# An attention unit's value product placed one moment later in TensorE's program

**Trace summary.** The page is one execution under the profiler, slowest core; times in us unless marked ns, Lnnn a source line. Parts: engine busy times, 40 slices in busy tenths (PEclk is TensorE's granted clock), DMA queues, the critical chain, the costliest instruction groups (busy, mean ns, idle before and its releaser), DMA issues.

```text
span 1008.5 us, 20247 instructions
## 1 busy us (share of the span) xinstructions
PE 861.0 (85%) x7356; PEld 649.9 (64%) x7356; DVE 656.5 (65%) x1203; ACT 586.5 (58%) x853; POOL 355.0 (35%) x629
## 2 busy tenths in 40 slices
PE   4678999889899867888851599999999999999990
PEld 2233333433333436777741499999999999999990
DVE  3776655778544645777747677667676766757633
ACT  1357787466778425777631367565665756666543
POOL 2555433454422222333210504443434344343321
PEclk9899999999999988999985599999999999999995
DMA  9321231222200100000006466757666575776416
GB/s 279 64 43 37 38 44 32 44 38 51 45 17 17 32 16 2 2 22 22 22 2 234 164 213 187 238 167 234 199 209 223 177 233 178 233 204 194 146 22 177
DMA packets 87735, 113.41 MB, mean 112 GB/s; under 512 B 57963, under 2 KB 77112, under 8 KB 78840
## 3 DMA queue, kind: packets, MB, share of 16 engines
q1 hardware_dynamic: 78840, 100.52, 32.6%
q0 software_dynamic: 8832, 12.06, 6.5%
HBM read 87.53 MB, written 12.45 MB: 99 GB/s over the span
## 4 chain that ended last, share of the span: by engine, by line
PE 70%; DVE 11%; ACT 9%; issue 5%; DMA 4%; POOL 1%; SPq 1%; DVEq 0%; ACTq 0%; POOLq 0%
PE PS L1642 13%; PE PS L1644 13%; PE PS L1643 13%; PE PS L1466 6%; PE PS L1376 5%; PE PS L1443 4%; ACT PF L661 3%; PE PS L1437 2%; ACT CPT L683 2%; PE PS L1515 2%; PE PS L1538 2%; DVE CLG L1066 2%; PE PS L1550 2%; PE PS L1396 2%; PE PS L1339 2%
## 5 line engine op out<-in xcount | busy, mean ns | idle before, releaser
L661 ACT ACTIVATE PF<-PS 128x1024 f32<-128x1024 f32 x190 | 185.5, 1024 | 62.3 <-PE PS L1443 62.0
L1642 PE MATMUL PS<-XH,WH 128*128 128x256 f32 x736 | 212.5, 289 | 1.7 <-DVE XL L1264 1.4
L1644 PE MATMUL PS<-XH,WL 128*128 128x256 f32 x736 | 210.3, 286 | 0.0
L1643 PE MATMUL PS<-XL,WH 128*128 128x256 f32 x736 | 210.3, 286 | 0.0
L1260 DVE TENSOR_TENSOR WL<-RAWW,WH 128x2048 fp32r<-128x2048 f32 x69 | 157.8, 2288 | 28.3 <-ACT WH L767 28.3
L1642 PEld LDWEIGHTS PS<-XH,WH 128*128 128x128 f32 x736 | 143.1, 194 | 2.3 <-DVE XL L1264 1.8
L1643 PEld LDWEIGHTS PS<-XL,WH 128*128 128x128 f32 x736 | 143.3, 195 | 0.0
L1644 PEld LDWEIGHTS PS<-XH,WL 128*128 128x128 f32 x736 | 143.1, 194 | 0.0
L767 ACT CAST WH<-RAWW 128x2048 fp32r<-128x2048 f32 x69 | 131.4, 1904 | 16.4 <-DMA RAWW<-in_experts 16.4
L613 POOL DMA_INDIRECT YA<-EO,NOW x46 | 90.8, 1975 | 131.0 <-DMA YA<-EO,NOW 70.8
L778 ACT ACTIVATE SG<-PS 128x512 f32<-128x512 f32 x92 | 55.2, 599 | 117.6 <-PE PS L1644 116.7
(11 more groups left out here) (205 smaller groups left out, 1478.3 us busy)
## 6 DMA issues: line engine op xcount, KB each, us to landing
RAWW<-in_experts SPq DMA_DIRECT2D x69, 1024.0 KB, 5.0
XD<-X SPq DMA_DIRECT2D x4, 512.0 KB, 2.9
YA<-X SPq DMA_DIRECT2D x4, 512.0 KB, 5.3
X<-YA SPq DMA_DIRECT2D x8, 256.0 KB, 4.5
out<-X SPq DMA_DIRECT2D x8, 256.0 KB, 2.1
X<-in_x SPq DMA_DIRECT2D x1, 1024.0 KB, 7.8
hide<-in_hides SPq DMA_DIRECT2D x1, 800.0 KB, 6.4
X<-in_x SPq DMA_DIRECT2D x1, 768.0 KB, 8.2
```

Source lines behind the costliest of these rows:

```text
L661: act.activation(PF[:, n % GSLOTS], ps_s[:, n % GBANKS].rearrange("p e n -> p (e n)"), ACT.Exp, scale=SCALE).then_inc(s_gexp, 1)
L1642: pe.matmul(into, hs, hm, start=start, stop=False, skip_group_check=True)
L1643: pe.matmul(into, hs, lm, start=False, stop=False, skip_group_check=True)
L1644: return pe.matmul(into, ls, hm, start=False, stop=stop, skip_group_check=True)
```

**Timings so far.**

| | before |
|---|---|
| median of 3 runs, us | 1011.19 (1010.97 to 1013.88) |
| profiled execution's own time, us | 1010.34 |
| its span in the trace, us | 1008.5 |
| TensorE busy, us | 861.0 (85%) |
| VectorE busy, us | 656.5 (65%) |
| ScalarE busy, us | 586.5 (58%) |
| TensorE busy from 100 to 150 us | 48.43 of 50 |
| TensorE busy from 200 to 250 us | 45.69 of 50 |
| TensorE busy from 300 to 350 us | 46.52 of 50 |

**Task.**

```python
x = hidden                                    # 4 rows of 512 in name; here 2 x 1024 tokens, 16 heads of 16, 4 key heads
x = x + global_latent_attn(rmsnorm(x, norm1_w), ...)   # mask: causal
x = x + local_gqa_attn(rmsnorm(x, norm2_w), ...)       # mask: 0 <= i - j < 64
def sdpa(q, k, v, mask):
    scores = jnp.where(mask, einsum('bhqd,bhkd->bhqk', q, k) / sqrt(HD), -1e30)
    return einsum('bhqk,bhkd->bhqd', softmax(scores), v)
x = _layernorm(x0 + x)
x = _layernorm(x + xattn(x, ctx, ctx, mask, ...))
x = _layernorm(x + ffn(x, router_w, gate_w, up_w, down_w))
```

**Modification.** The value product of a unit leaves the moment of its last half and stands in the next one, at the head of TensorE's program for that moment, ahead of its scores. TILE_END, from which the places of `turn_out`, `turn` and `normalise_heads` are counted, moves by one moment as well, and one more empty moment stands at the end of the list.

```diff
-MOMENTS += [(LAST_STEP + 1, None, None)] * 3
+MOMENTS += [(LAST_STEP + 1, None, None)] * 4
...
-TILE_END = {HALF_MOMENT[LAST_HALF[LAST_UNIT[tile]]]: j for j, tile in enumerate(TILES)}
+VALUES = {HALF_MOMENT[LAST_HALF[n]] + 1: n for n in range(len(UNITS))}
+TILE_END = {HALF_MOMENT[LAST_HALF[LAST_UNIT[tile]]] + 1: j for j, tile in enumerate(TILES)}
...
             for m, (s, half, k) in enumerate(MOMENTS):
+                if m in VALUES:
+                    values(VALUES[m])
                 for n in SCORES.get(m, ()):
                     scores(n)
-                if half is not None and half == LAST_HALF[HALVES[half][0]]:
-                    values(HALVES[half][0])
                 if m - 2 in TILE_END:
                     turn(TILE_END[m - 2])
```

**Outcome.** Change in run time: -0.52%.

| | before | with the change |
|---|---|---|
| median of 10 runs, us | 1011.0 (1008.63 to 1013.88) | 1006.71 (1001.12 to 1009.5) |
| ratio to before | 1 | 0.9948, 95% interval 0.9931 to 0.9965 |
| profiled execution's own time, us | 1010.34 | 1006.55 |
| its span, us | 1008.5 | 1004.7 |
| TensorE busy, us | 861.0 | 861.7 |

The kernel became faster by about 5.3 us (0.0052 × 1011; the ratio is taken over all ten runs of each, whose means lie 5.3 us apart and whose medians 4.3). TensorE has the same work to within 0.7 us, and a busy share that even rose; what changed is idle time.

The account below looks back on a forecast made before the run. TensorE was taken to bound the attention units. Waits gave 4.8 us at best, plus 1 to 2 from VectorE, less 1 to 2 for later chores, not all counting: about 2 us gained, 1009 us, range 1003 to 1015.5.

Parts of the forecast that it names:

- the product passes only its moment's projections and turns: In the attention units, the product moves past these and the moment boundary only, still ahead of the next scores.
- TensorE bounds the stage: Attention units, about 50 to 370 us: TensorE busy 48.4 of 50 us from 100 to 150 us, exponentials fitting beside it.
- TensorE's idle time at the scores would stay at 8.8 us: In the attention units, the 8.8 us that TensorE idles at scores should not change.
- the work between two scores that wait for ScalarE stays the same: Reason given for TensorE's unchanged 8.8 us idle at scores in the attention units.
- a cost of 1 to 2 us: Last steps: the chain of results starts later by the work the product lets past, perhaps 1 to 2 us.
- The waits named as shrinking: Product's wait for its exponential, 2.3 us; TensorE's ahead of the turn, 6.4; part of VectorE's 20.2 at the copy-out.
- half a microsecond for each of five: TensorE's wait for the copied-out result ahead of the turn: 5 cases, 0.5 us gained in each.
- the term of 1 to 2 us for VectorE: VectorE's 20.2 us wait at the copy-out, blocking later chores in short steps: a part shrinks, gaining 1 to 2 us.
- a loss of 1 to 2 us: Later chores, counting in the last steps where no other units hide them: 1 to 2 us subtracted from the gain.
- the three waits in the sum: Product's own, 2.3 us; TensorE's ahead of the turn, 5 × 0.5 us; VectorE's at the copy-out, 1 to 2 us.
- The feared way to slower: Short steps and tail: late heads miss fixed turning places, 1 us in some six steps, 1017 us; slower had chance 0.19.

**Why the prediction was right, and what it missed.**

The main cause of the measured gain (ratio 0.9948, 0.9931 to 0.9965; 5.3 us of 1011) is an order within TensorE's program. In the shorter steps (a step is one tile's stretch of the list that all engines follow, a moment one place in it) the value product stood ahead of chores of its moment that other engines were waiting for, the heads' product above all, the turn of its rows and projections, while its own result was needed later. TensorE works through these in the program's order: in step 3 the heads' product starts at 79.01 us, when the value product ahead of it, from 78.02 us, is done, and the residual's wait for it is 4.01 us; with the product behind it, 2.92. At the eight tiles where a value product stood so, these waits sum to 30.9 us before and 22.3 after. With the product put back ahead of these chores (still behind the result's turn) they sum to 30.3 us and the kernel took 1014.37 us, ratio 1.0038; with only the 19 of 102 products that share a moment with the heads' product or the rows' turn let past, 21.6 us and 1009.53 us, ratio 0.9985. Both leave the result's chores (copy-out, turn, normalising) late, as the change does; that alone gave 1015.14 us, ratio 1.0044. With the chores late the product's place is worth 9.7 us, and the 19 products carry 6 of them; where the other 3.7 lie, at projections or at the product's own wait, is not shown. About 1.6 us of the distance to the kernel with late chores alone is a fall of TensorE's granted clock in one step of that trace.

The Trainium skill ("Trainium Architecture — The Big Picture", section "Inside one NeuronCore") states that each engine has its own instruction stream and that the engines synchronize only through semaphores. The traces give the price of ready work ahead of urgent work in one such stream: in step 3, the 1.09 us by which the two waits at the residual differ.

Point by point:

- That the product passes only its moment's projections and turns was right. That TensorE bounds the stage held in the long steps, which gained nothing (busy for 22.7 of 23.0 us in step 6), but less in the short ones where the gain lies (15.4 of 18.8 us in step 3, where the chain of waits also runs over ScalarE and VectorE). That TensorE's idle time at the scores would stay at 8.8 us was wrong: it fell to 6.0. The step that failed is "the work between two scores that wait for ScalarE stays the same". It does, but its order decides when the chores inside it hand over, and with the change VectorE waited 5.9 us less for the heads' product and ScalarE 3.9 us less for projections. What the product lets past was counted only as a delay of its own result, a cost of 1 to 2 us; it was the gain.
- The waits named as shrinking did shrink: the product's own, 2.3 us, is gone from the list; TensorE's at the turn went from 6.4 to 3.0 us, where half a microsecond for each of five was reckoned; VectorE's at the copy-out went from 20.2 to 11.6. The first two do not carry the gain: with the copy-out alone back in its old place the product's own wait is gone as well and the wait at the turn is only 1.7 us, and the kernel took 1010.68 us, ratio 0.9996. (With the turn and the normalising alone one moment later the wait at the turn fell to 3.2 us and the kernel took 1017.69 us, ratio 1.0067.) The third does: that same run has VectorE waiting 29.4 us at the copy-out and loses 4.8 us against the change, so the term of 1 to 2 us for VectorE was right in kind and too small.
- The later chores were weighed as a loss of 1 to 2 us. Alone they cost 4.5 us (1015.14 us, ratio 1.0044); with the product moved they gain about 3, since the product alone gave only 0.9979. Most of the cost alone is seen in that trace: in two steps the later copy-out comes behind other chores of VectorE and TensorE idles for it at the turn (1.55 and 1.73 us, for 0.25 and none before), and in a third a projection runs at the lower clock, 2.53 us for 1.53. How often the clock falls there in other executions is not known.
- The direction and the range (1003 to 1015.5) held, in part by luck. The size was too small, 2 us for 5.3: the largest term, the chain that no longer stands behind a value product, was put at nothing, two of the three waits in the sum do not carry the gain, and the range was wide enough to hold the rest. At the start of the cross attention the trace is 7.1 us ahead (0.9 of it from before the first moved instruction), at the router's sums 4.5; a lower granted clock (0.74 for 0.79, and 0.64 for 0.70, in windows moved by the lead) stands beside the difference.
- The feared way to slower was that late heads miss the fixed places at which TensorE turns them. The later chores alone did make the kernel slower, but TensorE's wait for normalised heads was 1.0 us in that trace as in the one before: in two of the three steps that lost time it waited for the copy-out ahead of the result's turn, in the third for a residual. With both moves together the kernel gained.

**What to carry to other kernels.**

Ask of every instruction in an in-order program who waits for its result, and let work that nobody waits for stand behind work that feeds another engine; an equal sum of work between two waits does not mean an equal time. When a producer moves, move its consumers in the other engines' programs by the same distance, or they stand at the head of theirs and hold up what is behind them: here each half of the change alone gave +4.5 and -2.1 us, and both together -5.3. Price such a move by the chain of waits, not by the wait of the moved instruction.

**What was not expected of the hardware.**

Nothing new in durations: the value product takes 1.06 us at the full clock and the exponential 1.02 us in both traces. Only the granted clock moved without any change in the code concerned. In the cross attention it was lower in the trace that arrived there earlier (0.74 for 0.79, over the same work). And in the attention steps it fell once, around 200 us, in five of the six experiments' traces, each time at a projection for which TensorE had waited (1.18 to 2.29 us): the projection took 1.93 to 2.85 us there, and 1.53 us at the full clock. The traces before and after have such waits too, of 1.18 and 1.73 us, without a fall, so what decides it is not shown. The times of the changed kernel spread over 8.4 us, from 1001.12 to 1009.5; those of the kernel before spread over 5.3 us in the ten runs beside them and over 9.7 us in 28 others, so the spread is not the change's.
